# A recurrent scan: folding the 16 key products of a row down to 4 on TensorE, with both state products first in DVE's step

### What is the reference?

```python
def step(s, inp):
    q_, w_, k_, v_, a_, b_ = inp
    sa = jnp.einsum('bhij,bhj->bhi', s, a_)
    s = s * w_[:, :, None, :] + sa[..., None] * b_[:, :, None, :] + v_[..., None] * k_[:, :, None, :]
    return (s, jnp.einsum('bhij,bhj->bhi', s, q_))
_, y = jax.lax.scan(step, s0, (qt, wt, kt, vt, at, bt))
```

### What does the change do?

TensorE gets a third task in the step: after the state's four additions it waits for the first product and adds its 16 key products of each row in four matmuls of 128 columns with the identity, so that 4 partial sums a row stand in a new PSUM bank. DVE's first sum reads those 128 numbers instead of 512. TensorE's order within the additions becomes both value-key matmuls, then both of DVE's outer products; DVE's order becomes both products, then the first sum.

```diff
+FOLD = 4
...
+        folded = ctx.enter_context(nc.psum_tensor("ps_folded", [P, BANK], F32))[:, 0:HALF_I * GH * FOLD]
...
                     pe.matmul(ps[:, h, :], c.ident[:], kv[:, tau % 4, h * BANK:(h + 1) * BANK], start=False, stop=False,
                               skip_group_check=True)
+                for h in range(2):
                     pe.wait_ge(o_ready[h], t + 1)
                     pe.matmul(ps[:, h, :], c.ident[:], outer[:, h, :], start=False, stop=True,
                               skip_group_check=True).then_inc(added[h], 1)
+
+                pe.wait_ge(prod_ready[0], t + 1)
+                terms = prod[:, tau % 4, 0, 1, :].rearrange("p (r q j) -> p r q j", j=FOLD, q=HS // FOLD)
+                for q in range(HS // FOLD):
+                    last = pe.matmul(folded, c.ident[:], terms[:, :, q, :], start=(q == 0), stop=(q == HS // FOLD - 1))
+                last.then_inc(fold_done, 1)
...
             def sum_a(t, tau, h):
-                dve.wait_ge(prod_ready[h], t + 1)
-                dve.tensor_reduce(sa[:, h, 0:HALF_I * GH],
-                                  prod[:, tau % 4, h, 1, :].rearrange("p (r j) -> p r j", j=HS), AX_X, ALU.add).then_inc(sa_link, 1)
+                if h == 0:
+                    dve.wait_ge(fold_done, t + 1)
+                    terms = folded.rearrange("p (r j) -> p r j", j=FOLD)
+                else:
+                    dve.wait_ge(prod_ready[h], t + 1)
+                    terms = prod[:, tau % 4, h, 1, :].rearrange("p (r j) -> p r j", j=HS)
+                dve.tensor_reduce(sa[:, h, 0:HALF_I * GH], terms, AX_X, ALU.add).then_inc(sa_link, 1)
...
                 products(t, half, par, tau, 0)
+                products(t, half, par, tau, 1)
                 sum_a(t, tau, 0)
-                products(t, half, par, tau, 1)
                 dve.wait_ge(sa_link, 2 * t + 1)
```

More of the change, by code:

```diff
@@ L883, in scan_stage @@
         kv_ready, y_done, sa_link, outer_zero = sem("kv_ready"), sem("y_done"), sem("sa_link"), sem("outer_zero")
-        first_in, head_in, part_link = sem("first_in"), sem("head_in"), sem("part_link")
+        first_in, head_in, part_link, fold_done = sem("first_in"), sem("head_in"), sem("part_link"), sem("fold_done")
         HEAD = 2
```

### What does the profiler show before the change?

How to read it: one execution, slowest core, us unless ns; L and a number is a source line. 1 busy time by engine, 2 the same in 40 slices (tenths; PEclk the granted TensorE clock), 3 DMA queues, 4 the chain that set the end, 5 groups by cost and what they waited for, 6 DMA issues and landing times. The chain is left out here.

```text
span 1365.3 us, 17325 instructions
## 1 busy us (share of the span) xinstructions
PE 1067.6 (78%) x4544; PEld 756.6 (55%) x4544; DVE 958.8 (70%) x2052; ACT 389.6 (29%) x793; POOL 568.8 (42%) x613
## 2 busy tenths in 40 slices
PE   7999994888788257777777743742699999999994
PEld 6888883555455122222222212532588888888884
DVE  1666766579899859999999977868555445544531
ACT  2333331255655500000000002320434444444431
POOL 0000000011123279999999966623933233233321
PEclk9999996788888689999999985655899999999997
DMA  3232222001111173202232014110454334333112
GB/s 104 74 92 85 75 86 72 8 20 66 38 38 42 66 110 47 36 15 42 46 46 46 8 27 175 61 47 0 174 155 120 81 71 117 101 85 85 32 24 74
DMA packets 108387, 91.87 MB, mean 67 GB/s; under 512 B 55396, under 2 KB 100072, under 8 KB 108200
## 3 DMA queue, kind: packets, MB, share of 16 engines
q1 hardware_dynamic: 91944, 78.54, 20.5%
q0 software_dynamic: 7680, 10.49, 4.6%
q10 hardware_dynamic: 8704, 2.10, 1.0%
HBM read 68.83 MB, written 24.38 MB: 68 GB/s over the span
## 5 line engine op out<-in xcount | busy, mean ns | idle before, releaser
L1758 PE MATMUL ps_ffn<-ffn_w,ffn_xT 128*128 x960 | 236.4, 396 | 5.5 <-DVE ffn_xT L1851 5.5
L1758 PEld LDWEIGHTS ps_ffn<-ffn_w,ffn_xT 128*128 128x128 f32 x960 | 177.1, 190 | 43.5 <-issue 6.2
L1000 PE MATMUL ps_scan<-scan_outer,ident 128*128 128x512 f32 x256 | 137.4, 618 | 76.2 <-DVE scan_outer L1012 76.2
L1030 DVE TENSOR_TENSOR scan_prod<-ps_scan,scan_vec 128x1024 f32<-128x1024 f32 x128 | 155.4, 1214 | 2.5 <-PE ps_scan L1000 2.2
L1857 DVE TENSOR_TENSOR ffn_hid_f<-ps_ffn,ffn_silu 128x512 f32<-128x512 f32 x80 | 55.3, 691 | 128.6 <-PE ps_ffn L1758 76.0
L997 PE MATMUL ps_scan<-scan_kv,ident 128*128 128x512 f32 x256 | 131.1, 594 | 0.9 <-POOL scan_kv L954 0.9
L1000 PEld LDWEIGHTS ps_scan<-scan_outer,ident 128*128 128x128 f32 x256 | 43.4, 189 | 159.5 <-DVE scan_outer L1012 143.5
L954 POOL TENSOR_TENSOR scan_kv<-scan_vec 128x1024 f32<-128x1024 f32 x64 | 128.8, 2014 | 0.9 <-DMA scan_vec<-scan_rows 0.6
L1778 PE MATMUL ps_ffn<-ffn_w,ffn_hid 128*128 x320 | 122.7, 417 | 3.2 <-DVE ffn_hid L1861 2.3
L1369 ACT ACTIVATE out_sq<-out_yc 128x512 f32<-128x512 f32 x8 | 5.0, 630 | 364.5 <-DVE out_yc L1414 364.5
L1707 POOL TENSOR_TENSOR ffn_words<-ident 128x1 f32<-128x1 f32 x40 | 7.6, 190 | 235.8 <-DVE ffn_y_out L1867 230.3
(11 more groups left out here) (354 smaller groups left out, 2240.6 us busy)
## 6 DMA issues: line engine op xcount, KB each, us to landing
raw<-in_w SPq DMA_DIRECT2D x27, 1024.0 KB, 5.3
scan_vec<-scan_rows SPq DMA_DIRECT2D x28, 320.0 KB, 7.4
tok_xT_in<-in_xT SPq DMA_DIRECT2D x32, 256.0 KB, 2.8
tok_x_in<-in_x SPq DMA_DIRECT2D x32, 256.0 KB, 2.7
scan_rows<-mix_scan SPq DMA_DIRECT2D x8, 768.0 KB, 3.6
scan_rows<-mix_v_raw SPq DMA_DIRECT2D x8, 256.0 KB, 2.1
scan_rows<-mix_scan SPq DMA_DIRECT2D x8, 256.0 KB, 2.2
y_rows<-scan_y ACTq DMA_DIRECT2D x32, 64.0 KB, 4.9
```

Of the source, the lines that this page charges most:

```text
L1000: pe.matmul(ps[:, h, :], c.ident[:], outer[:, h, :], start=False, stop=True, skip_group_check=True).then_inc(added[h], 1)
L1030: dve.tensor_tensor(prod[:, tau % 4, h].rearrange("p m (i e) -> p m i e", e=GC), state, vecs, ALU.mult).then_inc(prod_ready[h], 1)
L1758: last = pe.matmul(ps_up[:, s % 2, m, :], xT[:, t % 2, a, k, :], w13[:, bass.ds(slots[t], 1), m, b, k, h * HN:(h + 1) * HN].rearrange("p o ...
```

### What were the times without the change?

| what | us |
|---|---|
| median of the runs | 1362.61 |
| profiled execution, and its span | 1367.04, 1365.3 |
| whole span, busy: PE, DVE, ACT, POOL | 1067.6, 958.8, 389.6, 568.8 |
| 600 to 660 us, busy of 60: PE, weight load, DVE, POOL | 44.59, 16.82, 59.09, 56.70 |
| the same stretch, granted clock of PE | 1.00 |
| scan, 500 to 800 us: DVE's outer product ends PE's idle time | 73.8 |
| the same: DVE's products end POOL's idle time | 0.4 |

### What did the forecast say?

TensorE's queue was taken to close the loop: 1.27 + 0.10 + 0.86 + 1.72 + 1.02 + 0.06 = 5.03 us a step, 0.11 to 0.13 over 4.92. Times 64 steps, 7 to 8 us lost: 1370 us, range 1359 to 1384.

### Did it help?

The kernel now needs 0.61% more time.

The changed kernel takes 1371.26 us (median of eight runs; 1366.33 to 1376.35) beside 1363.06 us for eight runs of the kernel before: a ratio of 1.0061 (95% interval 1.0036 to 1.0085), 8.2 us more.

The account below looks back on a forecast made before the run.

Parts of the forecast that it names:

- The loop on TensorE: In each scan step, TensorE's queue from first product to next first product takes 5.03 us, 0.11 to 0.13 over 4.92.
- The rival: Fold and key-value matmuls overlap more, so the step falls to GpSimd's 4.85 us, 1358 us; faster by over 0.2%: 0.19.
- a shorter step can win only 0.02 to 0.08 us: GpSimd, busy 56.70 of 60 us, stands close behind DVE, limiting a shorter DVE step's win to 0.02 to 0.08 us.
- The shorter sum: On DVE, one of two 689 ns reductions, with a quarter of the elements, should take 0.2 to 0.3 us.
- DVE's own loop: DVE's sums and outer products now follow one another; its own loop was put at 4.6 to 4.8 us a step.

### Why was the prediction right, and where it was thin?

The main cause: the fold stands in TensorE's queue ahead of both key-value matmuls and of the matmul that the next first product waits for, and this string, 5.05 us, is longer than the old step of 4.92 us, which DVE set. With one key-value matmul taken out of it, and the fold and all of DVE's work kept, the kernel took 1355.90 us, a ratio of 0.9932 to the kernel before; with half of the fold taken out, 1358.50 us, 0.996; with the string whole, as changed, 1371.26 us, 1.0061.

**The loop on TensorE.** The forecast was that TensorE's string closes the loop, in 5.03 us a step from first product to first product. Part by part the trace of the changed kernel has, with the forecast in brackets: 1.28 us (1.27) until the fold starts, 0.99 (0.96) for the fold, 1.72 (1.72) for the key-value matmuls, 1.06 (1.08) for the first outer product's matmul and the hand-over: 5.05 us, where the kernel before had 4.92. The Trainium skill, page "PSUM — Partial Sum Buffer", section "Engine vs sequencer instructions", says that matmuls start and complete in program order, though a weight load may run beside one. The trace agrees: while the first outer product lay ready, for 0.49 us in a step of the changed kernel, TensorE was still issuing the matmuls ahead of it.

**The rival, and what it had wrong.** The forecast's rival was that the work on TensorE overlaps more, so that the step falls to GpSimd's pace of 4.85 us and the kernel to 1358 us, a time below the range that the forecast itself gave. TensorE's string was not shorter than its sum, so this did not happen. The pace was right, though the forecast gave no working for it (GpSimd's busy share before, 56.70 of 60 us, would make 4.65): in both kernels with a shortened string GpSimd starts its key-value products 4.85 us apart, and late in the scan the step is 4.84 to 4.87 us, with TensorE waiting for them. But the forecast that a shorter step can win only 0.02 to 0.08 us missed: over the whole scan both kernels took 4.79 us a step, 0.13 less than before. GpSimd enters the scan with a lead: the steps took 4.70 to 4.73 us until it was used up, after some 27 of the 64 steps with half of the fold left out and some 35 with one key-value matmul left out, and only then did GpSimd's pace set the step.

**The shorter sum.** DVE's sum of 128 numbers was put at 0.2 to 0.3 us; it took 0.30, where 512 took 0.69. The Trainium skill, page "VectorE: DVE Perf Modes", section "The TRN2 errata", gives (N + 151) / 0.96 ns for an f32 addition of N numbers; carried over to this sum that would be an estimate of 291 ns, and the trace has 300.

**Where it was thin: DVE's own loop.** The forecast put DVE's operations alone at 4.6 to 4.8 us a step. That left out the first sum's wait for the fold, 0.2 us (the sum starts 2.48 us after the first product with the whole fold, 2.27 with half of it). With one key-value matmul left out and the fold whole, DVE's first products came 4.73 us apart as long as GpSimd was ahead, waits included. So the number held, but by luck: from start to start DVE's operations take only about 4.5 us (an estimate from these traces: 1.13 + 1.14 + 0.33 + 0.61 + 0.72 + 0.61 = 4.54), and the omitted wait made up the difference. The end wasn't touched, since TensorE's loop is longer.

**What it did not see: the new orders close a loop by themselves.** The forecast didn't ask what the new orders cost without the fold. With both new orders and no fold the kernel took 1375.71 us (ratio 1.009), 5.10 us a step: the second product now follows the first at once, and the matmul of the second outer product, hidden behind the first sum before, ends only when it is due. The fold shortens that loop by 0.39 us (0.30 us of sum instead of 0.69), and lengthens TensorE's string by 0.99. And with the old orders kept and the fold merely added and never read, the time was the same as before (1366.05 beside 1365.80 us). So neither "the fold costs 8 us" nor "the order costs 8 us" is right: the loss belongs to the two together, and the fold moved the binding wait from the second product to the first.

**Not settled.** TensorE's new order with DVE's old one and no fold was not run; the starts of the kernel that had both of these and an unread fold (1380.24 us, 5.15 us a step) only suggest that this order would cost by itself. A version that does all of the work with a string short enough was not tried.

### What carries over to other kernels?

In a loop over four engines, write down for each engine the string of instructions that its program order puts between a result and the next one that depends on it, by starts, and take the longest; an instruction moved to an idle engine costs its full length if it lands in that string, and nothing if it lands where the engine was waiting. Do this for every half or bank of the state, not only for the first: a new order that shortens one loop can uncover the next, here at 5.05, 5.09, 5.10 and 5.15 us a step for four arrangements, all longer than the old 4.92. Look at the next floor before: here GpSimd's 4.85 us left 0.07 us a step to win for good. An engine that enters the loop ahead can hide its pace until its lead is used up, here for 27 to 35 of 64 steps, so read a step late in the loop as well as an early one.

### What did the runs show of the hardware?

An f32 matmul of 128 columns with the identity runs as two instructions; eight of them, with their weight loads, held the queue for 0.99 us, against 0.86 us for two instructions of 512 columns, the same columns in all. The extra 0.1 us goes with TensorE's restart after a wait: a stream that didn't wait took 0.89 us for the same eight (719.41 to 720.30 in the kernel before with an unread fold added). The same 0.1 us showed again where the second key-value matmul had to wait: 1.82 us for the two matmuls of 512 columns, against 1.72.

On DVE, two operations of 512 numbers start 0.60 to 0.61 us apart where the second needn't wait for the first, and 0.71 to 0.72 where it does, though either lasts 0.68 to 0.69: a dependence between neighbours costs 0.11 us, which a reordering pays or saves without any change in the work.
